# A 16-head attention layer on one core: batch-wise projection, attention and output blocks against one stage over groups of four heads, with projection, rotation and output as side jobs

### What does this kernel compute?

```python
h = _layernorm(x) * (1 + ca) + sa
qkv = jnp.einsum('bsh,hf->bsf', h, wqkv).reshape(b, s, 3, H, D)      # b=2, s=1024, H=16, D=64
q, k, v = (qkv[:, :, 0], qkv[:, :, 1], qkv[:, :, 2])
q = rope_alternate(q, pos)
k = rope_alternate(k, pos)
q = q / jnp.sqrt(jnp.float32(D)).astype(q.dtype)
logits = jnp.einsum('bqhd,bkhd->bhqk', q, k)
probs = jax.nn.softmax(logits + causal, axis=-1)
ctx = jnp.einsum('bhqk,bkhd->bqhd', probs, v).reshape(b, s, H * D)
x = x + ga * jnp.einsum('bsf,fh->bsh', ctx, wo)
```

### Which lines change?

The blocks of both batch entries become one block, `attend_wide`, written out without loops. It goes over eight groups of four heads (four groups per batch entry). The first group's projection and rotation run ahead; after that, each of the 32 items of a group (64 per two groups) carries at most one side job on a PSUM bank of its own (`side`): for the next group a Q and K projection of one token tile (512 columns), V projections of two tiles (2 x 256 columns) or the turning of the rotated parts, and for the last group its output product. The low part of the rotation moves from DVE to POOL for all but the first group. Q, K and V are written straight into the tiles that the scores read; only the copy of Q with its halves swapped still goes by DMA, in four pieces of tokens. The output weights are multiplied by the gate once on POOL, so the output product needs no gating and no turning, and DVE adds it to x from PSUM. The turned inverse of the row sums goes through the same PSUM banks as the turned probabilities, and the context has one PSUM tile in place of two. The gates for both layers are made as rows in the start block, where the normalisation now waits for 6 steps in place of 12.

```diff
-def project_rope(core, c, b, wqkv, rope, Qp, Kp, V):
...
-def attend(core, c, U, Qp, Kp, V, ctxT, q_orders, k_heads):
...
-def project_out(core, c, b, layer, units, ctxT, wo):
...
+def attend_wide(core, c, wqkv, rope, wo):
+    U = 2
+    HPG = 4
+    GROUPS = B * H // HPG
+    tiles = [(G, a, i) for G in range(GROUPS) for a in range(HPG // U) for i in ORDER]
+    TILES = len(tiles) // GROUPS
+    N = TILES * U
+    ITEMS = GROUPS * N
...
+    TURN, INVERT, CONTEXT, NORMALISE = 2, 3, 4, 6
...
+    SPREAD = 4
+    PIECES = [(0, 4), (4, 6), (6, 7), (7, 8)]
...
+    jobs = {}
+    for k in range(TPB, CHUNKS):
+        n = (k // TPB - 1) * N + SPREAD * (k % TPB)
+        jobs[n] = ("project", k)
+        jobs[n + 6] = ("turn", k)
+        if k % 2:
+            jobs[n + 3] = ("values", k // 2)
+    for G in range(GROUPS):
+        for half in range(OUTS):
+            jobs[(G + 1) * N + SPREAD * 2 * (half + 1) + 3] = ("output", OUTS * G + half)
...
+            for G in range(GROUPS):
+                for j, (t0, t1) in enumerate(PIECES):
+                    sp.wait_ge(t_read, G * TPB + t1)
+                    tokens = slice(t0 * P, t1 * P)
+                    sp.dma_start(Qs[G % 2][0:HD0, :, tokens], QK[G % 2][HD0:P, 0, :, tokens]).then_inc(swapped[j], 16)
+                    sp.dma_start(Qs[G % 2][HD0:P, :, tokens], QK[G % 2][0:HD0, 0, :, tokens]).then_inc(swapped[j], 16)
...
+            for n in range(TOTAL):
+                if n < ITEMS:
+                    scores(n)
+                if n in jobs:
+                    done = queue.index(jobs[n])
+                    wait_read(pe, queue[done - 1] if done else ("turn", 6))
+                    run(jobs[n])
+                if 0 <= n - TURN < ITEMS:
+                    turn(n - TURN)
+                if tile_at(n, CONTEXT) is not None:
+                    turn_inverse(tile_at(n, CONTEXT))
+                if 0 <= n - CONTEXT < ITEMS:
+                    context(*divmod(n - CONTEXT, U))
...
+            for n in range(TOTAL):
+                if tile_at(n, NORMALISE) is not None:
+                    normalise(tile_at(n, NORMALISE))
+                if n < ITEMS:
+                    row_max(n)
+                kind, k = jobs.get(n, ("none", 0))
+                if kind == "project":
+                    rotate(k)
+                if 0 <= n - TURN < ITEMS:
+                    evacuate(dve, dve.tensor_copy, n - TURN, 0)
+                if tile_at(n, CONTEXT) is not None:
+                    take_inverse(dve, dve.tensor_copy, tile_at(n, CONTEXT), 0)
+                if kind == "output":
+                    add_output(k)
+                if tile_at(n, INVERT) is not None:
+                    invert(tile_at(n, INVERT))
...
@@ block0
-        for b in range(B):
-            project_rope(core, c, b, wqkv, rope, Qp, Kp, V)
-            attend(core, c, 2, Qp, Kp, V, ctxT, 2, 2)
-            project_out(core, c, b, 0, H // 2, ctxT, wo)
+        attend_wide(core, c, wqkv, rope, wo)
```

More of the change, by code:

```diff
@@ L164, in _ @@
                               wm[:, layer, GB * D:(GB + 1) * D], start=True, stop=True)
-            for b in range(B):
-                last = pe.matmul(row_a_ps[:, b, :], silu_b[:, 1, b, :], wm[:, 1, GA * D:(GA + 1) * D],
-                                 start=True, stop=True)
+                for b in range(B):
+                    last = pe.matmul(row_a_ps[:, layer, b, :], silu_b[:, layer, b, :],
+                                     wm[:, layer, GA * D:(GA + 1) * D], start=True, stop=True)
             last.then_inc(products, 1)
@@ L446, in attend, with task_of @@
-def attend(core, c, U, Qp, Kp, V, ctxT, q_orders, k_heads):
-    HW = P // U
-    LOOPS = H // U // 2
-    TILES = 2 * TPB
-    tiles = [(a, i) for a in range(2) for i in ORDER]
-    items = [(p, h) for p in range(TILES) for h in range(U)]
-    N = len(items)
-    width = [(i + 1) * P for _, i in tiles]
-    chunks = [-(-w // BANK) for w in width]
-    first_chunk, n_chunks = [], 0
-    for p, h in items:
-        first_chunk.append(n_chunks)
-        n_chunks += chunks[p]
-    through = [U * sum(chunks[:p + 1]) // 2 for p in range(TILES)]
-    INVERT, CONTEXT, COPY, NORMALISE = 2, 3, U + 3, U + 4
-    with core.scope() as s:
-        Qs = [s.sbuf(f"Qs{i}", [P, q_orders, U, S], F16) for i in range(2)]
-        Ks = [s.sbuf(f"Ks{i}", [P, k_heads, S], F16) for i in range(2)]
-        Vs = [s.sbuf(f"Vs{i}", [P, TPB, U, HW], F32) for i in range(2)]
+def attend_wide(core, c, wqkv, rope, wo):
[6 more added lines that the diff above has]
+    ITEMS = GROUPS * N
+    width = [(i + 1) * P for _, _, i in tiles for _ in range(U)]
+    chunks = [-(-w // BANK) for w in width]
+    TURN, INVERT, CONTEXT, NORMALISE = 2, 3, 4, 6
+    TOTAL = ITEMS + NORMALISE + 1
+    turns = []
+    for n in range(TOTAL):
+        if 0 <= n - TURN < ITEMS:
+            turns += [("prob", n - TURN, k) for k in range(chunks[n - TURN])]
+        if (n - CONTEXT) % U == 0 and 0 <= n - CONTEXT < ITEMS:
+            turns.append(("inv", (n - CONTEXT) // U, 0))
+    turn_no = {key: q for q, key in enumerate(turns)}
+    RING = 3
+    SPREAD = 4
+    PIECES = [(0, 4), (4, 6), (6, 7), (7, 8)]
+    piece_of = [j for j, (t0, t1) in enumerate(PIECES) for _ in range(t0, t1)]
+    CHUNKS = GROUPS * TPB
+    OUTS = 2
+    warm = [("turn", t - 3) if kind == "turn" else (kind, t) for t in range(TPB + 3)
+            for kind in (("project",) if t < TPB else ()) + (("values",) if t < TPB and t % 2 else ())
+            + (("turn",) if t >= 3 else ())]
+    warm = [(kind, t // 2 if kind == "values" else t) for kind, t in warm]
+    jobs = {}
[8 more added lines that the diff above has]
+            jobs[(G + 1) * N + SPREAD * 2 * (half + 1) + 3] = ("output", OUTS * G + half)
+    for half in range(OUTS):
+        del jobs[GROUPS * N + SPREAD * 2 * (half + 1) + 3]
+    queue = [jobs[n] for n in sorted(jobs)]
+    def task_of(m):
+        p, h = divmod(m, U)
+        return tiles[p] + (h,)
+    with core.scope() as s:
+        QK = [s.sbuf(f"QK{i}", [P, 2, HPG, S], F16) for i in range(2)]
+        Qs = [s.sbuf(f"Qs{i}", [P, HPG, S], F16) for i in range(2)]
+        V = [s.sbuf(f"V{i}", [P, TPB, HPG, HD0], F32) for i in range(2)]
+        by_cos = [s.sbuf(f"by_cos{i}", [P, 2, HPG, HD0], F32) for i in range(RING)]
+        by_sin = [s.sbuf(f"by_sin{i}", [P, 2, HPG, HD0], F32) for i in range(RING)]
+        turned = [s.sbuf(f"turned{i}", [P, 2 * HPG, HD0], F32) for i in range(RING)]
+        parts = [s.sbuf(f"parts{i}", [P, 2 * HPG, 2, HD0], F16) for i in range(2)]
@@ L486, in attend @@
-        staged = [s.sem(f"staged{i}") for i in range(2)]
-        (scored, maxed, exped, t_done, inv_made, inv_ready, inv_copied, pv_done, ctx_done) = (
-            s.sem(n) for n in ("scored", "maxed", "exped", "t_done", "inv_made", "inv_ready", "inv_copied",
-                               "pv_done", "ctx_done"))
+        ctx_ps = s.psum("ctx_ps", [P, BANK])
+        side = s.psum("side", [P, BANK])
+        (scored, maxed, exped, t_done, inv_made, inv_ready, pv_done, ctx_done) = (
+            s.sem(n) for n in ("scored", "maxed", "exped", "t_done", "inv_made", "inv_ready", "pv_done", "ctx_done"))
@@ L513, in turns @@
-        def turns(eng, item_tasks, tile_tasks):
-            for n in range(N):
-                steps(n, FIRST, item_tasks, tile_tasks)
-            with eng.Fori(1, LOOPS, 1) as it:
-                for n in range(N):
-                    steps(n, it, item_tasks, tile_tasks)
-            for n in range(N, N + NORMALISE + 1):
-                steps(n, LOOPS - 1, item_tasks, tile_tasks)
+        bank = {}
+        warm_banks = [score[i][:, k * BANK:(k + 1) * BANK] for i in range(2) for k in range(2)]
@@ new lines, in attend_wide, with wait_read @@
+        turn_banks = [side[:], probT_ps[0][:], probT_ps[1][:]]
+        for kind, kinds, banks in (("a", ("project", "values"), warm_banks), ("t", ("turn",), turn_banks)):
+            for n, job in enumerate([job for job in warm if job[0] in kinds]):
+                bank[job] = banks[n % len(banks)]
+        for job in queue:
+            bank[job] = side[:]
+        def wait_read(eng, job):
+            kind, k = job
+            eng.wait_ge({"project": rope_read, "values": v_read, "turn": t_read, "output": o_read}[kind], k + 1)
@@ L522, in _, with tile_at @@
+        def tile_at(n, lag):
+            p, rest = divmod(n - lag, U)
+            return p if rest == 0 and 0 <= p < len(tiles) else None
         @block.sync
         def _(sp):
-            def load(u, a):
-                heads = bass.ds(u * U, U)
-                sp.dma_start(Qs[a][:, 0], Qp[:, heads, :]).then_inc(staged[a], 16)
-                if q_orders == 2:
-                    sp.dma_start(Qs[a][0:HD0, 1], Qp[HD0:P, heads, :]).then_inc(staged[a], 16)
-                    sp.dma_start(Qs[a][HD0:P, 1], Qp[0:HD0, heads, :]).then_inc(staged[a], 16)
-                sp.dma_start(Ks[a][:], Kp[:, bass.ds(u * k_heads, k_heads), :]).then_inc(staged[a], 16)
```

(272 more changed lines are left out.)

278 lines of the change are left out of this document (55 added, 223 removed).

### Where does the old version spend its time?

One profiled execution on the slowest core, in us unless ns is written; L12 is line 12 of the kernel. 1 busy time (PEld: TensorE's weight loads), 2 busy tenths in 40 slices (PEclk: granted clock), 3 DMA queues, 4 the chain that ended last, 5 costly groups with the idle time before them and its releaser, 6 DMA issues. The chain is left out here.

```text
span 1387.0 us, 26373 instructions
## 1 busy us (share of the span) xinstructions
PE 1118.0 (81%) x8777; PEld 693.2 (50%) x8777; DVE 834.9 (60%) x1720; ACT 691.2 (50%) x1578; POOL 316.2 (23%) x319
## 2 busy tenths in 40 slices
PE   5968999999895999999958799578888888512872
PEld 3435666777443667776645786332223222401552
DVE  6966777777485777777633232697787770362110
ACT  2885666666285666666522112337676676301310
POOL 2860000000384000000014003461111111005675
PEclk9988999999997999999978999799999999555996
DMA  4003223220003032222020894023000000311432
GB/s 144 1 29 94 62 69 104 71 60 0 1 1 101 22 97 88 61 60 60 0 69 31 258 274 124 21 32 51 13 1 2 2 2 1 92 37 25 86 55 23
DMA packets 80129, 80.59 MB, mean 58 GB/s; under 512 B 9856, under 2 KB 63024, under 8 KB 79920
## 3 DMA queue, kind: packets, MB, share of 16 engines
q1 hardware_dynamic: 69936, 71.54, 18.2%
q0 software_dynamic: 6656, 6.43, 2.9%
q10 hardware_dynamic: 3456, 1.57, 0.4%
HBM read 34.22 MB, written 8.47 MB: 31 GB/s over the span
## 5 line engine op out<-in xcount | busy, mean ns | idle before, releaser
L609 DVE TENSOR_REDUCE negmax<-score 128x1 f32<-128x128 f32 (+7 forms) x256 | 193.9, 757 | 135.4 <-PE score L555 133.7
L642 ACT ACTIVATE prob<-score,negmax 128x128 f32<-128x128 f32 (+7 forms) x256 | 191.0, 746 | 67.9 <-DVE negmax L609 65.4
L1538 ACT ACTIVATE PT<-st 128x512 f32<-128x512 f32 (+3 forms) x384 | 164.2, 499 | 72.2 <-PE st L1440 71.1
L552 PE MATMUL score<-Ks,Qs 128*128 128x512 f16 (+3 forms) x768 | 172.9, 335 | 25.2 <-DMA Vs<-V 21.3
L397 POOL TENSOR_TENSOR turned<-by_cos,by_sin 128x256 f32<-128x256 f32 x128 | 112.9, 902 | 305.2 <-DVE by_sin L372 303.0
L582 PE MATMUL ctx_ps<-probT,Vs 128*64 128x128 f32 x2304 | 178.3, 283 | 0.0
L566 PE MATMUL probT_ps<-identf,prob 128*128 128x128 f32 x1152 | 171.3, 276 | 0.0
L1589 DVE TENSOR_REDUCE parts<-mx 128x2 f32<-128x1024 f32 (+3 forms) x160 | 137.4, 899 | 25.1 <-PE mx L1421 24.1
L598 ACT COPY probT<-probT_ps 128x128 f32<-128x128 f32 (+2 forms) x192 | 81.6, 425 | 125.8 <-PE probT_ps L566 125.8
L582 PEld LDWEIGHTS ctx_ps<-probT,Vs 128*64 128x64 f32 x2304 | 120.9, 136 | 39.1 <-issue 37.2
L566 PEld LDWEIGHTS probT_ps<-identf,prob 128*128 128x128 f32 x1152 | 124.1, 142 | 14.5 <-issue 2.1
(11 more groups left out here) (267 smaller groups left out, 1707.8 us busy)
## 6 DMA issues: line engine op xcount, KB each, us to landing
w_up<-L_ffn_W SPq DMA_DIRECT2D x48, 256.0 KB, 3.3
Qs<-Qp SPq DMA_DIRECT2D x16, 512.0 KB, 3.2
Qs<-Qp SPq DMA_DIRECT2D x32, 256.0 KB, 4.8
Ks<-Kp SPq DMA_DIRECT2D x16, 512.0 KB, 5.4
Vs<-V SPq DMA_DIRECT2D x16, 512.0 KB, 5.9
w_down<-L_ffn_W SPq DMA_DIRECT2D x24, 256.0 KB, 3.9
w_up<-L_ffn_w SPq DMA_DIRECT2D x8, 256.0 KB, 3.8
w_down<-L_ffn_w SPq DMA_DIRECT2D x8, 256.0 KB, 4.1
```

Of the source, the lines that this page charges most:

```text
L552: pe.matmul(out[:, k0:k1], Qs[a][:, order, h, i * P:(i + 1) * P], Ks[a][:, h if k_heads > 1 else 0, k0:k1], start=(order == 0), stop=(orde ...
L609: dve.tensor_reduce(negmax[:, n % 4:n % 4 + 1], score[n % 2][:, 0:width[p]], AX_X, ALU.max, negate=True).then_inc(maxed, 1)
L642: act.activation(prob[n % 2][:, 0:width[p]], score[n % 2][:, 0:width[p]], ACT.Exp, bias=negmax[:, n % 4:n % 4 + 1], accum_out=total[:, p % ...
L1538: act.activation(PT[e % RINGS][:, r, 0:width], st[n % RINGS][:, 0:width], ACT.Exp)\
```

### What were the times without the change?

| what | value |
|---|---|
| time, median of 3 executions | 1390.28 us (1389.28 to 1391.23) |
| the profiled execution's own time | 1388.79 us |
| its span | 1387.0 us |
| mean granted PE clock | 0.913 |
| PE busy over the span | 1118.0 us (81%) |
| DVE busy | 834.9 us (60%) |
| ACT busy | 691.2 us (50%) |
| POOL busy | 316.2 us (23%) |

### What was predicted before the run?

The prediction took PE to bound the first layer's attention. It set 34 us of removed PE idle time against 17 us for side jobs, 17 us won, and so forecast 1373 us, between 1356 and 1391.

### What happened to the run time?

Run time went up by 4.6%.

The changed kernel took 1453.41 us (median of four executions, 1452.75 to 1456.11), the kernel before beside it 1390.76 us. The ratio is 1.0457, with a 95% interval of 1.0441 to 1.0472: slower by some 63 us, where 17 us less were forecast.

A forecast was written before the change was run, and what follows sets the result against it.

The forecast's parts named there:

- 34 us of standing still won: PE's idle time before the first item and between the batch entries goes: about 11 + 23 = 34 us.
- 17 us lost to the side jobs: In the items' pipeline, PE waits an estimated 0.3 us on each of 56 chunks, 17 us.
- what bounds the stage: First layer's attention: PE, busy 237.6 of 240 us; its multiplication there stays, so nothing is won inside the items.
- the hole between the batch entries: From 352 to 455 us PE idles 23 us, 10.6 in one wait for V's load; claimed to go.
- DVE's average slack: DVE idles 2.1 us per four items ahead of row maxima, against 1.4 us new work; fits on average.
- The other side: Rotation's 1.4 us reaches PE nearly whole per chunk, plus side and context bank waits: 45 us against 34, 1401 us.

### Why was the prediction wrong?

**The cause.** The forecast was 1373 us: 34 us of standing still won, 17 us lost to the side jobs. The changed kernel took 1453.4 us because the turned inverse of the row sums shares the two PSUM banks of the turned probabilities. With the inverse turned into free columns of the context bank, all else kept (the turned inverse went unread there, and the scaling used it unturned), the kernel took 1353.6 us, 99.8 us less, and PE's three waits for copies out of those banks, 42.3 + 21.5 + 12.9 = 76.7 us in 93 places, were gone. The mechanism: with only probabilities in the two banks, the copy that PE needs for the next turning was asked for at least one item earlier, and a context product or the next scores lie between. In a tile with more than 512 keys an item takes both banks, and the inverse behind it needs the first of them at once; PE stands until DVE or ACT has copied 512 columns (0.68 or 0.59 us), and everything behind it in PE's queue stands too. In tiles with fewer keys the inverse takes the bank that the next item would have had free, and the next item's turning waits in place of it, in 27 of 29 places where DVE has a rotation to do as well.

**The share of the rotation.** In the items that carry a projection, DVE does two products of 0.68 us ahead of that copy. With those products moved behind the copies alone, the kernel took 1405.2 us, 48.2 us less. With the banks no longer shared, the same move made 5 us more. So the rotation lengthens the waits at the shared banks and costs nothing where they aren't shared; of the 99.8 us, about 46 (1405.2 - 1358.8) are there even when the copies come first. The last group of heads in the changed kernel, which has no projection and no rotation beside it, shows the same: PE waits 5.3 us at eight inverses there.

**What was forecast rightly: what bounds the stage.** That PE's multiplication is the limit, and that nothing is won inside the items, holds: with the inverse out of the way PE was busy 198.7 of 200 us, against 237.6 of 240 in the items of the kernel before.

**Rightly: 34 us of standing still removed.** The kernel with the inverse out of the shared banks took 35.7 us less than the kernel before (1389.3 - 1353.6). From the first projection to the router PE's work was the same, 632.0 us busy against 631.3, and its idle time fell from 63.5 to 24.3 us, 39 us. The waits for the load of V, 21.3 us, and the hole between the batch entries were gone, as forecast; some 4 of the 39 us (9.2 - 5.1) lie in the first projection, from which nothing had been forecast. That kernel left a part out, so the 35.7 us show what the idle time was worth and not what a complete kernel would take.

**The step that failed: "I put 0.3 us on each of the 56 chunks, 17 us".** The term was the price of the side jobs for the items' pipeline, an estimate set beside DVE's average slack. Where it had 17 us, the changed kernel lost 99.8 us. It was wrong twice. The side jobs by themselves cost nearly nothing: without the shared banks PE's waits in the items were 1.2 us at the scores and 0.4 us at the context, and DVE took the 77 us of rotation products out of its slack. And the item loop itself had been changed in a way that the sum left out altogether: the change puts the inverse into the list of turnings that alternate over two banks, and the sum had no term for it. The rows that would have priced it were those of the kernel before: turning the inverse waited 0.0 us there, going to free columns of the context's tile, of which there were two in turn, while a copy of 512 columns took DVE 0.68 us and ACT 0.59 us. As an estimate from these, 64 tiles of more than 512 keys times such a copy make some 40 us, more than all that was to be won; the runs put it at 46 us with the rotation behind the copies (1405.2 - 1358.8), and the rotation ahead of them added the rest.

**The other side was named, with the wrong reason.** The forecast's way to a slower kernel was the rotation arriving at PE nearly whole, with waits for the side bank and the context bank, 1401 us. The side bank cost 5.9 us of waits, the single context bank none in the changed kernel and 0.4 us with the inverse in it, and the shared banks of the turned probabilities were not on the list.

### What carries over to other kernels?

In a ring of two PSUM banks, count how far behind the reuse of a bank is in the order of the matrix engine, not how many columns go through it: one small entry of 128 columns between two large ones took away the distance that hid the copies, at a price of 100 us. A side job on the copying engine was harmless here as long as that distance was there, and cost 48 us for its 77 us of work when it wasn't; so price each bank's chain (turn, copy, next turn) at the widest item, and only then the averages. Here PE was busy 87% of the time and every other engine less than 64%, and the list of PE's waits named the copies out of the two banks at once.

The Trainium skill bears on where such an inverse can go. Its page "PSUM — Partial Sum Buffer", section "PSUM bank collisions raise a hardware error", says that TensorE and a reading engine must not be in one bank and partition quadrant at the same time, even at other columns. By that rule an inverse in the single context bank could be copied only between two context products. Sharing the banks of the turned probabilities avoids that; whether it was the reason for the change is not on record. No run here shows such a collision, and the one with the inverse in the context bank never read it there.

### What was not expected of the hardware?

The idle time that the profile shows before a matmul can be less than what a wait costs. From the changed kernel to the one with the inverse out of the shared banks, PE's waits in the attention fell by 76.7 us at the turnings, 5.9 us at the side bank and 2.6 us at the scores, 85.2 us in 121 places, while the stage became 760.0 - 656.3 = 103.7 us shorter. The other 18.5 us are 0.15 us for each of these waits in the mean. They stand in the profile as busy time: PE's in this stage fell by 21.4 us, from 653.4 to 632.0, at the same 5649 instructions, and all its idle time by 82.3 us. What can make it up is the end of the matmul before a wait. Eight turned blocks of 128 columns take 1.04 us and one alone 0.27 us, so that in a stream each takes (1.04 - 0.27) / 7 = 0.11 us, and a matmul before a wait shows 0.27 - 0.11 = 0.16 us that nothing overlaps. The Trainium skill says the same in "TensorE: Matmul & The Clock Gate", section "Step-by-step: what each phase is for": a matmul's drain is hidden only by the next one. These traces agree, with 0.16 us.

It is not a fixed price for each wait in the list. With the rotation products behind the copies alone, PE's list had 28 waits less than in the changed kernel (95 against 123), and its busy time in the stage fell by only 2.1 us, to 651.3. Waits shorter than the 0.16 us would cost time and leave no idle time in the profile, which would explain it; that is not shown.
